# First attention of an eight-block transformer kernel: biases as matrix products, divisions moved, work by halves

## Time and profile before

| | before |
|---|---|
| median of 3 runs | 325.13 us (322.88 to 326.14) |
| the profiled execution's own time | 324.47 us |
| its span on the slowest core | 322.7 us (cores 316.2 to 322.7) |
| granted clock of the cores, mean | 0.904 to 0.935 |
| PE busy | 276.5 us (86%), 2638 matrix instructions |
| DVE busy | 222.5 us (69%) |
| ACT busy | 178.2 us (55%) |
| POOL busy | 126.6 us (39%) |
| chain that ended last | PE 65%, DVE 14%, ACT 11%, POOL 4%, issue 4%, DMA 2% |

### The profile page before, as it was taken

How to read it: one execution, slowest core, us unless ns; L and a number is a source line. 1 busy time by engine, 2 the same in 40 slices (tenths; PEclk the granted TensorE clock), 3 DMA queues, 4 the chain that set the end, 5 groups by cost and what they waited for, 6 DMA issues and landing times.

```text
span 322.7 us, 6738 instructions; the slowest of 8 cores (316.2 to 322.7 us)
## 1 busy us (share of the span) xinstructions
PE 276.5 (86%) x2638; PEld 197.6 (61%) x2638; DVE 222.5 (69%) x570; ACT 178.2 (55%) x363; POOL 126.6 (39%) x140
## 2 busy tenths in 40 slices
PE   0969789879999999889886994999988798889993
PEld 0746338536888887436652683788885588456662
DVE  1586987674767778666556898758816764668995
ACT  2212044634967985375806976556772697145551
POOL 2334142994000002247524433656511494226652
PEclk9995599979999999999959999999999655699999
DMA  7996000050074661000000000000000000000000
GB/s 171 283 341 229 1 0 0 3 225 39 3 260 142 228 202 81 2 0 2 4 2 0 0 2 0 2 3 3 2 2 0 2 2 3 1 2 0 2 2 33
DMA packets 3590, 18.38 MB, mean 57 GB/s; under 512 B 823, under 2 KB 1119, under 8 KB 2023
## 3 DMA queue, kind: packets, MB, share of 16 engines
q1 hardware_dynamic: 3415, 17.71, 16.5%
q10 hardware_dynamic: 144, 0.25, 0.2%
HBM read 17.69 MB, written 0.26 MB: 56 GB/s over the span
## 4 chain that ended last, share of the span: by engine, by line
PE 65%; DVE 14%; ACT 11%; POOL 4%; issue 4%; DMA 2%; SPq 0%; DVEq 0%; ACTq 0%
PE PS L1909 8%; PE PS L1499 4%; PE PS L2002 3%; ACT MA L767 3%; DVE MA L1160 3%; POOL MA L480 3%; PE PS L2069 2%; PE PS L1896 2%; PE PS L1900 2%; PE PS L2065 2%; PE PS L2066 2%; PE PS L1897 2%; DMA EAR<-in_early 2%; PE PS L1503 2%; PE PS L1505 2%
## 5 line engine op out<-in xcount | busy, mean ns | idle before, releaser
L1909 PEld LDWEIGHTS PS<-W,MA 128*128 128x128 f32 x224 | 29.4, 192 | 4.0
L499 POOL TENSOR_TENSOR MA<-MA 120x1024 f16<-120x1024 f32 x12 | 26.2, 2187 | 12.3 <-ACT MA L705 12.2
L1909 PE MATMUL PS<-W,MA 128*128 128x128 f32 x224 | 29.5, 275 | 0.0
L487 POOL TENSOR_TENSOR ARS<-AVE,EXPO 128x2 f32<-128x2 f32 x4 | 3.2, 794 | 61.5 <-DVE AVE L932 61.5
L1160 DVE TENSOR_REDUCE MA<-PS 128x4 f32<-128x480 f32 x32 | 19.4, 652 | 10.0 <-PE PS L1761 10.0
L730 ACT ACTIVATE MA<-PS,B1P 128x512 f32<-128x512 f32 x32 | 21.9, 683 | 6.0 <-PE PS L1909 3.1
L545 POOL TENSOR_TENSOR MA<-MA 128x512 f16<-128x512 f32 x16 | 18.5, 1158 | 16.3 <-ACT MA L853 16.3
L699 ACT ACTIVATE MA<-PS 120x1024 f32<-120x1024 f32 x16 | 16.4, 1025 | 4.8 <-PE PS L1795 3.7
L556 ACT ACTIVATE ANT<-PS 128x256 f32<-128x256 f32 (+2 forms) x16 | 6.4, 409 | 21.9 <-PE PS L1711 8.0
L1499 PE MATMUL PS<-SELX 128*128 128x512 f16 x50 | 17.1, 482 | 1.2 <-issue 1.2
L859 ACT ACTIVATE MA<-PS 128x512 f32<-128x512 f32 x16 | 9.6, 597 | 13.9 <-PE PS L2069 13.9
(11 more groups left out here) (387 smaller groups left out, 887.8 us busy)
## 6 DMA issues: line engine op xcount, KB each, us to landing
AA<-in_split SPq DMA_DIRECT2D x9, 1024.0 KB, 5.3
W<-in_w SPq DMA_DIRECT2D x2, 2048.0 KB, 19.6
MA<-in_mid SPq DMA_DIRECT2D x1, 1216.0 KB, 12.0
ROW<-in_rows SPq DMA_DIRECT2D x1, 512.0 KB, 7.8
SELX<-in_select SPq DMA_DIRECT2D x1, 512.0 KB, 17.6
EAR<-in_early SPq DMA_DIRECT2D x1, 384.0 KB, 6.4
X<-in_x SPq DMA_DIRECT2D x1, 256.0 KB, 5.3
LAT<-in_late SPq DMA_DIRECT2D x1, 256.0 KB, 17.6
```

What stands on the lines that cost most here:

```text
L499: pool.tensor_tensor(ETL[u % 3][0:S2], ET[u % 2][0:S2], ETH[u % 3][0:S2], ALU.subtract).then_inc(sem["at_etl"], 1)
L1909: last = mm(bank((4, 0)[(e - 1) % 2], N * b, N * b + N), HID[:, c, N * b:N * b + N], W2[:, e - 1, c, :], start=(c == 0 and b == 0), stop=( ...
```

```diff
+    pool.wait_ge(loaded["early2"], 16)
+    pool.tensor_copy(KVM[:, :, D + H:D + 2 * H], BD[:, :, 0].unsqueeze(1).to_broadcast([128, NB, H])).then_inc(by("ind"), 1)
...
-    pool.wait_ge(loaded["c"], 16)
-    split("a2", C[:, :, :])
...
-    w, half, scale = mid("pj"), HALF[:, 1, :], SCL[1]
...
+    pool.wait_ge(*ready("compared", 1))
+    step(pool.tensor_tensor(HALF[:, 0, :], ABS[:, 0, :], HALF[:, 0, :], ALU.subtract))
+    pool.tensor_tensor(HALF[:, 0, :], HALF[:, 0, :], SCL[0], ALU.mult).then_inc(by("fcw"), 1)
+    for h in range(2):
+        pool.wait_ge(sem["a1_din"], h + 1)
+        q = QK[:, 0, 2 * h:2 * h + 2, :].rearrange("p b (h d) -> p b h d", h=H)
+        pool.tensor_tensor(q, q, DIN[:, 2 * h:2 * h + 2, H:2 * H].unsqueeze(3).to_broadcast([128, 2, H, HD]),
+                           ALU.mult).then_inc(sem["a1_qn"], 1)
+    def spreads(j):
+        for h in range(2):
+            pool.wait_ge(sem["a1_mv"], 6 * j + 3 * h)
+            pool.tensor_tensor(ARS[:, 2 * h:2 * h + 2], AVE[:, 2 * h:2 * h + 2], EXPO[:, 0:2], ALU.pow).then_inc(sem["a1_rs"], 1)
+    spreads(1)
+    pool.wait_ge(*ready("compared", 2))
+    step(pool.tensor_tensor(HALF[:, 1, :], ABS[:, 1, :], HALF[:, 1, :], ALU.subtract))
+    pool.tensor_tensor(WPJ[:, :, :].rearrange("p c d -> p (c d)"), HALF[:, 1, :], SCL[1], ALU.mult).then_inc(by("wpj"), 1)
...
+    pool.wait_ge(loaded["c"], 16)
+    split("a2", C[:, :, :])
...
+    kq = QK[0:S2, 1, :, :]
+    wait("sub", 1)
+    act.activation(kq, kq, ACT.Exp).then_inc(sem["a1_exp"], 1)
     act.wait_ge(*ready("ones"))
+    wait("kv_ps", 2)
+    copy(VV[0:S2, :, 0:D], bank4(0, D, S2), "a1_copied")
     act.wait_ge(*ready("tiny_ps"))
     act.activation(FBV, bank(6, 0, D, R0), ACT.Copy).then_inc(by("fbv"), 1)
     act.activation(A8X, bank(6, 128, 128 + HD, HD), ACT.Copy).then_inc(by("a8x"), 1)
     act.wait_ge(loaded["mid"], 16)
-    act.activation(ABS.rearrange("p a f -> p (a f)"), RAW[:, 0:2 * F0], ACT.Abs).then_inc(by("abs"), 1)
-    wait("q", 3)
+    act.activation(ABS[:, 0, :], RAW[:, 0:F0], ACT.Abs).then_inc(by("abs"), 1)
+    wait("sub", 2)
     act.activation(QK[:, 0, :, :], QK[:, 0, :, :], ACT.Exp).then_inc(sem["a1_exp"], 1)
-    act.wait_ge(*ready("a1w_ps"))
...
+    act.activation(ABS[:, 1, :], RAW[:, F0:2 * F0], ACT.Abs).then_inc(by("abs"), 1)
     wait("qt_ps")
     copy(AQT[:, :, :], bank4(2), "a1_copied")
-    act.wait_ge(*ready("o2_ps"))
...
+    for h in range(2):
+        wait("ot_ps", h + 1)
+        copy(ANT[:, 2 * h:2 * h + 2, :], half4(2 + h), "a1_copied")
...
+    act.wait_ge(loaded["keep"], 16)
+    act.wait_ge(*ready("k3_ps"))
+    act.activation(KHL["a3"][:, 0, :], bank(4, 0, NB * S2), ACT.Identity, bias=vec("bk3")).then_inc(by("k3h"), 1)
+    act.wait_ge(*ready("o2_ps"))
+    act.activation(A1[:, :], bank(5, 0, D), ACT.Copy).then_inc(by("a1w"), 1)
+    act.activation(W2O[:, :], bank(5, D, 2 * D), ACT.Copy).then_inc(by("o2"), 1)
...
+        def less(ps, dst, at):
+            heads = ps.rearrange("p b (h d) -> p b h d", h=H)
+            high = QKM[0:ps.shape[0], at:at + 64].rearrange("p (b h) -> p b h", b=NB)
+            step(dve.tensor_reduce(high, heads, AX.X, ALU.max))
+            dve.tensor_tensor(dst.rearrange("p b (h d) -> p b h d", h=H), heads,
+                              high.unsqueeze(3).to_broadcast([ps.shape[0], NB, H, HD]), ALU.subtract).then_inc(sem["a1_sub"], 1)
         kq = QK[0:S2, 1, :, :]
         heads = kq.rearrange("p b (h d) -> p (b h) d", h=H)
-        high, total, inverse = (m[0:S2, 64:128] for m in (QKM, QKS, QKR))
+        total, inverse = (m[0:S2, 64:128] for m in (QKS, QKR))
         after("kv_ps", 1)
-        dve.tensor_tensor(kq, bank4(3, 128, S2), BC[0:S2, BK0, :].unsqueeze(1).to_broadcast([S2, NB, D]),
...
+        less(bank4(3, 128, S2), kq, 64)
         after("q_ps")
-        dve.tensor_tensor(q, bank4(2), BC[:, BQ0, :].unsqueeze(1).to_broadcast([128, NB, D]), ALU.add).then_inc(sem["a1_q"], 1)
...
+        less(bank4(2), QK[:, 0, :, :], 0)
+        after("exp", 1)
+        step(dve.tensor_reduce(total, heads, AX.X, ALU.add))
+        step(dve.reciprocal(inverse, total))
         dve.tensor_tensor(heads, heads, inverse.unsqueeze(2).to_broadcast([S2, 64, HD]), ALU.mult).then_inc(sem["a1_kn"], 1)
-        after("qk", 1)
...
+        dve.wait_ge(*ready("sums_ps", 1))
+        dve.tensor_scalar(SCL[0], bank(4), 1.0 / D, 1e-5, ALU.mult, ALU.max).then_inc(by("scales"), 1)
+        dve.wait_ge(loaded["early2"], 16)
         dve.wait_ge(*ready("tiny_ps"))
         dve.tensor_tensor(BDV, bank(6, 256, 384), early("bd"), ALU.mult).then_inc(by("bdv"), 1)
...
             ps = bank((1, 3)[h]).rearrange("p (b n) -> p b n", b=2)
             dve.tensor_tensor(KVM[:, 2 * h:2 * h + 2, 0:D], ps[:, :, 0:D],
                               early("bd").unsqueeze(1).to_broadcast([128, 2, D]), ALU.mult)
-            last = dve.tensor_tensor(KVM[:, 2 * h:2 * h + 2, D:D + H], ps[:, :, D:D + 1].to_broadcast([128, 2, H]),
...
+            dve.tensor_tensor(KVM[:, 2 * h:2 * h + 2, D:D + H], ps[:, :, D:D + 1].to_broadcast([128, 2, H]),
+                              BD[:, :, 0].unsqueeze(1).to_broadcast([128, 2, H]), ALU.mult).then_inc(sem["a1_kvm"], 1)
+        def compare(k):
+            w = RAW[:, F0 * k:F0 * k + F0]
+            dve.scalar_tensor_tensor(ABS[:, k, :], w, 2.0, SCL[k], ALU.mult, ALU.is_gt)
+            dve.scalar_tensor_tensor(HALF[:, k, :], w, -2.0, SCL[k], ALU.mult, ALU.is_gt).then_inc(by("compared"), 1)
         dve.wait_ge(loaded["mid"], 16)
-        w = RAW[:, 0:2 * F0].rearrange("p (a f) -> p a f", a=2)
...
+        dve.wait_ge(*ready("scales", 1))
+        compare(0)
+        def quotients(h):
             after("num_ps", h + 1)
-            ps = bank((0, 1)[h]).rearrange("p (b n) -> p b n", b=2)
...
+            ps = bank(h).rearrange("p (b n) -> p b n", b=2)
+            dve.reciprocal(DIN[:, 2 * h:2 * h + 2, :], ps[:, :, D:D + 2 * H]).then_inc(sem["a1_din"], 1)
+            after("din", h + 1)
             for b in range(2):
                 last = dve.tensor_tensor(OO[:, 2 * h + b, :].rearrange("p (h d) -> p h d", h=H),
                                          ps[:, b, 0:D].rearrange("p (h d) -> p h d", h=H),
-                                         DIN[:, 2 * h + b, :].unsqueeze(2).to_broadcast([128, H, HD]), ALU.mult)
...
+                                         DIN[:, 2 * h + b, 0:H].unsqueeze(2).to_broadcast([128, H, HD]), ALU.mult)
+            step(last)
+        def queries_added(h):
+            after("qn", h + 1)
+            at = slice(2 * h, 2 * h + 2)
+            dve.tensor_tensor(OO[:, at, :], OO[:, at, :], QK[:, 0, at, :], ALU.add).then_inc(sem["a1_o"], 1)
+        quotients(0)
+        queries_added(0)
+        quotients(1)
+        queries_added(1)
         dve.wait_ge(*ready("low_ps"))
-        dve.scalar_tensor_tensor(WFC[:, :], bank(7), GATE, ABS[:, 0, :], ALU.mult, ALU.add).then_inc(by("wfc"), 1)
+        dve.wait_ge(*ready("fcw"))
+        dve.scalar_tensor_tensor(WFC[:, :], bank(7), GATE, HALF[:, 0, :], ALU.mult, ALU.add).then_inc(by("wfc"), 1)
+        dve.wait_ge(*ready("sums_ps", 2))
+        dve.tensor_scalar(SCL[1].rearrange("p (c d) -> p c d", c=4), bank(5, 0, 128).unsqueeze(1).to_broadcast([128, 4, D]),
+                          1.0 / F0, 1e-5, ALU.mult, ALU.max).then_inc(by("scales"), 1)
+        dve.wait_ge(*ready("scales", 2))
+        compare(1)
         dve.wait_ge(*ready("bda_ps"))
         dve.tensor_tensor(BDA[:, :], bank(4, 0, D), early("bd"), ALU.mult).then_inc(by("bda"), 1)
-        after("proj_ps")
+        def moved(ps, h, j):
+            at = slice(2 * h, 2 * h + 2)
+            dve.tensor_tensor(x[:, at, :], half4(ps), x[:, at, :], ALU.add).then_inc(sem["a1_x"], 1)
+            after("x", 2 * j + h - 1)
+            for b in (2 * h, 2 * h + 1):
+                last = dve.bn_stats(AST[:, b, :], x[:, b, :])
+            last.then_inc(sem["a1_mv"], 1)
+            after("mv", 6 * j + 3 * h - 2)
+            dve.memset(PASS[:, 2:3], 0.0)
+            for b in (2 * h, 2 * h + 1):
+                last = dve.bn_aggr(AMV[:, b, :], AST[:, b, :])
+            last.then_inc(sem["a1_mv"], 1)
+            after("mv", 6 * j + 3 * h - 1)
+            dve.tensor_scalar(AVE[:, at], AMV[:, at, 1], LN_EPS, None, ALU.add).then_inc(sem["a1_mv"], 1)
+        def normed_half(h, j):
+            after("rs", 2 * j + h)
+            for b in (2 * h, 2 * h + 1):
+                dve.tensor_scalar(AN[:, b, :], x[:, b, :], AMV[:, b, 0:1], ARS[:, b:b + 1], ALU.subtract,
+                                  ALU.mult).then_inc(sem["a1_xn"], 1)
         after("xb")
-        dve.tensor_tensor(x[:, :, :], bank4(3), x[:, :, :], ALU.add).then_inc(sem["a1_x"], 1)
...
+        for h in range(2):
+            after("proj_ps", h + 1)
+            moved(h, h, 1)
+        for h in range(2):
+            normed_half(h, 1)
...
+            moved(6 + h, h, 2)
         for h in range(2):
-            after("rs", 3 + h)
...
```

(184 more changed lines are left out.)

122 lines of the change are left out of this document (15 added, 107 removed).

## The result

| | before | after |
|---|---|---|
| median of 20 runs | 325.44 us | 328.07 us |
| ratio, 95% interval | | 1.0074 [1.0051, 1.0097] |
| profiled execution, span of its slowest core | 324.47, 322.7 us | 328.62, 326.8 us |

The kernel became slower by 0.7%, 2.6 us.

What follows compares the result with a forecast made beforehand. Bound taken: no throughput limit, but a relay of PE, DVE and ACT with PE stretches at half clock. Terms summed to -3.6 us, a higher clock gave another -0.4: 321.1 us, range 317.6 to 325.0.

Steps and rivals of the forecast that it cites:

- Start: Ahead of the finished queries: three bias products +4.5 us, five warm-ups gone -2.25, first operand 0.6 earlier; together +1.7 us.
- Bias addition, the queries' division and two small products off the path: Queries to numerators: bias addition goes -0.7 us, division leaves the path -1, two small products leave the stretch -1.
- Halves behind the numerators: Behind the numerators the 1.53 us addition, turn, copy and projection run by halves: -2 us.
- Statistics and normalising by halves: Statistics, powers, normalising and turns by halves, with the wait for WFC already covered: -2 us.
- Three products between up and down projection: In the ternary feed-forward, three products come in between up and down projection: +1.4 us.
- Denser work keeps the clock up from 24 to 40 us: Denser PE work should keep the clock up for part of the formerly half-clock stretch, 24 to 40 us: -0.4 us.
- The later split of values is covered: Value split moved behind the slots delays only the next stage's powers, ahead of which some 2.7 us of room was seen.
- The strongest other side: Without warm-ups PE falls to half clock: the 3.70 us up-projection doubles, the down-projection loses about 3 us more; 328 us.

## Why the prediction was wrong

The prediction was 321.1 us, 4 us faster; measured were 328.07 us, slower by 0.7%. **The main cause is the clock: three bias products of a single row kept TensorE at 1.2 GHz until about 26 us on six of eight cores, where the kernel before had risen at 10 to 17 us.** With the same products given all 128 rows the kernel took 0.990 of the time before instead of 1.0074: 1.7%, 5.6 us, hang on their height. Three products that nobody reads, put into the kernel before, cost 2.3% with one row and 0.2% with 128. The places below are medians over the eight cores of one profile each; up to the down-projection's end they add up to +2.6 us, where -3.6 was forecast.

1. *Start: three bias products for 4.5 us, less warm-ups and the earlier load, in all +1.7 us.* The failing step. The queries' projection came 3.4 us later (18.58 for 15.22), though TensorE started 1.2 earlier. The bias products took 2.0 us each on six cores, 6 in all, and the projections between and behind them also ran at half clock (2.0 us for eight passes of 128 columns, 1.05 at full). I had taken the clock to rise as before, while single-row work stood in place of full work.
2. *Bias addition, the queries' division and two small products off the path: -2.7 us.* Near: from the queries to the numerators' end 10.7 us for 13.0, -2.3, with 7 to 8 of the 10.7 at half clock on most cores. With full-height bias products, at full clock, it was 7.4.
3. *Halves behind the numerators: -2 us.* Wrong sign: to the end of the output projection 7.4 us for 6.0. GpSimd divides the queries behind 2.5 us of ternary weights, and VectorE waited 2.25 us for it. I priced the division as parallel and didn't look at what stood ahead of it in its queue. With the division ahead of the weights this stretch took 6.4 us, yet the time stayed at 1.0089: the up-projection, partly at half clock, took 5.14 us for 3.67 on the slowest core.
4. *Statistics and normalising by halves: -2 us.* It gave 0.2. The last two entries were normalised beside GpSimd's weights, in 2.65 us instead of 0.60. The Trainium skill, SBUF — State Buffer, section Who interferes with whom, has VectorE and GpSimd share one pair of ports that is held for a whole instruction; the durations agree, 1.3 us for each of the two beside GpSimd's 1.27.
5. *Three products between up and down projection: +1.4.* From the up-projection's start to the down-projection's end 8.5 us for 8.2, so +0.3.
6. *Denser work keeps the clock up from 24 to 40 us: -0.4.* The clock still fell. Between its rise and 50 us it stood at half for 6.8 us on the median core, 8.5 in the kernel before, but at 32 to 40 us on most cores, behind the numerators and not ahead of them. What that cost steps 3 and 4 wasn't measured apart.
7. *The later split of values is covered.* It isn't: from the slots to the expert stage 7.8 us for 6.2. I judged that room on the profile's slowest core, whose six warm-ups ran at half clock (2.72 us) and hid it; five of eight cores run them in 1.46. With the split put back behind the powers 0.6 us of 1.6 came back, and the time (1.0056) wasn't told apart from 1.0074. The other 1.0 is in the traces: the slots' turn started 0.14 us behind the slots before and starts 1.1 behind them now, waiting for copies of keys that the change moved too. No run put these back.
8. *The strongest other side: with the warm-ups gone the clock falls to half in the up and down projections, 328 us.* The right time for the wrong place. The up-projection took 3.67 us on six cores and 4.8 on two; the half clock that cost the time came at the start. Missing warm-ups weren't what kept it low there: without bias products and without warm-ups in front the clock rose at 8 to 12 us. Some of the fear was right: in that kernel four of eight cores took 4.7 to 5.4 us for the up-projection.

With full-height products the same change stands 1.0% below the kernel before (0.7 to 1.3%), about 3.2 us of the 4.0 forecast, although its load made TensorE start 1 us later. That the sum comes near is luck: from the queries to the numerators' end it saves 5.6 us where 2.7 were forecast, and from there to the down-projection's end it takes 1.6 us more where 2.6 less were forecast, as the kernel with single rows does.

## What to carry to other kernels

Before a TensorE product replaces an addition on another engine, ask what it does to the clock and not only how long it lasts: products of a single row at the start of a program can hold everything behind them at half speed. Read the clock at the start from durations of like products, not from the granted-clock row. Judge the slack of a step on several cores, and price work given to an idle engine with what stands ahead of it in its queue.

## What the runs showed of the hardware

On one core of the changed kernel TensorE was busy 9.90 of 10 us from 6 to 16 and 9.07 from 16 to 26 and stayed at 1.2 GHz. In the three kernels whose biases or extra products had full height or were left out, the clock rose 3.2 to 6.7 us after TensorE's first product, on all 24 cores. In the four with single-row products it rose 17.7 to 21.2 us after it on 25 of 32 cores, and 5.2 to 9.5 on seven; why those seven differ isn't shown. The Trainium skill, TensorE: Matmul & The Clock Gate, Part 1, says that the default state is throttled and that activity releases the throttle; these traces agree that it starts at the lower of two levels (2.07 us for a product that takes 1.02 at the upper), and add that a busy engine isn't enough: single-row float32 products of 512 columns in between put the rise off to about 25 us on most cores. Whether rows in use or switching data matter, and how heights between 1 and 128 do, wasn't tried.
